# Eight-layer graph kernel: attention probabilities turned by VectorE and the DMA queue instead of TensorE, with a new order of calls

**Trace summary.** How to read it: one execution, slowest core, us unless ns; L and a number is a source line. 1 busy time by engine, 2 the same in 40 slices (tenths; PEclk the granted TensorE clock), 3 DMA queues, 4 the chain that set the end, 5 groups by cost and what they waited for, 6 DMA issues and landing times.

```text
span 410.0 us, 9489 instructions; the slowest of 8 cores (404.3 to 410.0 us)
## 1 busy us (share of the span) xinstructions
PE 386.5 (94%) x3170; PEld 356.0 (87%) x3170; DVE 308.0 (75%) x1165; ACT 232.5 (57%) x721; POOL 211.6 (52%) x335
## 2 busy tenths in 40 slices
PE   6799999999999999999999999999999999999770
PEld 6789999988998999899988889998999999989650
DVE  2363867668878877996999988867765845788996
ACT  3368897848614724413638967947863544445342
POOL 2202040627417755566578673662663551756885
PEclk9899999999999999999999999889999999999995
DMA  7995050100310000310002422010010000000012
GB/s 171 241 141 155 10 145 29 58 2 13 115 49 2 1 2 2 116 58 2 2 2 59 96 80 60 2 58 2 3 58 2 2 14 1 14 2 21 21 38 78
DMA packets 15216, 19.75 MB, mean 48 GB/s; under 512 B 1344, under 2 KB 15168, under 8 KB 15168
## 3 DMA queue, kind: packets, MB, share of 16 engines
q1 hardware_dynamic: 15168, 19.14, 17.8%
HBM read 17.57 MB, written 1.57 MB: 47 GB/s over the span
## 4 chain that ended last, share of the span: by engine, by line
PE 81%; DVE 6%; DMA 3%; ACT 2%; issue 2%; POOL 2%; SPq 1%; DVEq 0%; ACTq 0%; POOLq 0%
PE psum L103 20%; PE psum L105 18%; PE psum L104 18%; PE psum L661 5%; PE psum L570 5%; PE psum L584 3%; PE psum L559 3%; DMA v_bias<-in_L_gnn_bv_dram 3%; PE psum L631 3%; PE psum L623 2%; PE psum L718 2%; PE psum L511 1%; ACT probs L1178 1%; DMA edge<-in_adjT_dram 1%; PE psum L593 1%
## 5 line engine op out<-in xcount | busy, mean ns | idle before, releaser
L1178 ACT ACTIVATE probs<-scores,neg_max 128x128 f32<-128x128 f32 x192 | 74.3, 393 | 10.9 <-DVE neg_max L1715 10.9
L103 PE MATMUL psum<-high,hT_low 128*128 128x384 f32 x192 | 69.2, 360 | 0.3 <-ACT linear L1285 0.3
L105 PE MATMUL psum<-high,hT_high 128*128 128x384 f32 x192 | 64.7, 337 | 0.0
L104 PE MATMUL psum<-low,hT_high 128*128 128x384 f32 x192 | 64.7, 337 | 0.0
L1715 DVE CUSTOM_DVE_ANT_0 scores<-psum,edge_bias 128x128 f32<-128x128 f32 x192 | 43.0, 285 | 6.5 <-PE psum L559 3.9
L103 PE MATMUL psum<-xT_high,low 128*128 128x256 f32 x144 | 43.0, 298 | 2.0 <-DVE low L1659 1.1
L2787 POOL TENSOR_TENSOR z<-z,gain 128x384 f32<-128x384 f32 x28 | 30.1, 1075 | 27.6 <-DVE z L1891 21.3
L103 PE MATMUL psum<-hT_high,low 128*128 128x256 f32 x144 | 42.5, 295 | 0.6 <-DVE hT_low L1897 0.6
L105 PE MATMUL psum<-xT_high,high 128*128 128x256 f32 x144 | 41.4, 287 | 0.0
L104 PE MATMUL psum<-xT_low,high 128*128 128x256 f32 x144 | 41.3, 287 | 0.0
L105 PE MATMUL psum<-hT_high,high 128*128 128x256 f32 x144 | 40.5, 281 | 0.0
(11 more groups left out here) (160 smaller groups left out, 1125.5 us busy)
## 6 DMA issues: line engine op xcount, KB each, us to landing
out_dram<-x SPq DMA_DIRECT2D x8, 192.0 KB, 1.9
x<-in_x_dram SPq DMA_DIRECT2D x1, 1152.0 KB, 14.1
raw<-in_L_gnn_WlT_dram SPq DMA_DIRECT2D x2, 576.0 KB, 6.6
raw<-in_L_gnn_WsT_dram SPq DMA_DIRECT2D x2, 576.0 KB, 6.2
raw<-in_L_gnn_WrT_dram SPq DMA_DIRECT2D x2, 576.0 KB, 5.0
raw<-in_L_gnn_W_leftT_dram SPq DMA_DIRECT2D x2, 576.0 KB, 3.9
raw<-in_L_gnn_W_rightT_dram SPq DMA_DIRECT2D x2, 576.0 KB, 4.0
raw<-in_L_gnn_W_linT_dram SPq DMA_DIRECT2D x2, 576.0 KB, 5.4
```

The costliest lines, as they stand in the source:

```text
L103: pe.matmul(out, sl, mh, start=(i == 0), stop=False)
L104: pe.matmul(out, sh, ml, start=False, stop=False)
L105: last = pe.matmul(out, sh, mh, start=False, stop=(i == n - 1))
L1178: ins = act.activation(core.probs[:, g, pos, :], core.scores[:, g, pos, :], ACT.Exp, scale=-1.0, bias=core.neg_max[:, g, pos:pos + 1], acc ...
```

**Timings so far.**

| what | value |
|---|---|
| time, median of 3 runs | 411.24 us (410.86 to 411.99) |
| profiled execution, its own time | 411.72 us |
| its slowest core, span shown here | 410.0 us (cores: 404.3 to 410.0) |
| TensorE matmuls, busy | 386.5 us (94%), 3170 instructions |
| VectorE, busy | 308.0 us (75%), 1165 instructions |
| ScalarE, busy | 232.5 us (57%), 721 instructions |
| GpSimd, busy | 211.6 us (52%), 335 instructions |
| DMA, mean over the span | 48 GB/s |

**Task.**

```python
def L0(x, adj):                       # L2 is the same in form, with adj added twice and Wo behind it
    q, k, v = heads(x @ Wq + bq), heads(x @ Wk + bk), heads(x @ Wv + bv)
    scores = einsum('bhqd,bhkd->bhqk', q, k) / sqrt(HD) + beta * adj_e
    scores = where(adj_e > 0, scores, -9e15)
    probs = softmax(scores, -1)
    return einsum('bhqk,bhkd->bhqd', probs, v)

def L1_layer(h):                      # two of these; L3 is alike, with left and right scores
    u = einsum('bid,bjd->bij', h, h) / temper
    delta = softmax(u, -1) * adj
    attn = delta / (delta.sum(-1) + 1e-10)
    ctx = (attn * upper) @ (h @ wl.T + b_l) + diag(attn) * (h @ ws.T + b_s) + (attn * lower) @ (h @ wr.T + b_r)
    return relu((ctx - ctx.mean(-1)) / sqrt(ctx.var(-1) + eps) * g + beta)

x = layernorm(x + L0(x, adj))
x = layernorm(x + L1(x, adj))
x = layernorm(x + L2(x, adj, adj))
x = layernorm(x + L3(x, adj))
```

**Patch.** The probabilities lie in SBUF as blocks of 32 keys (`KB` = 4 blocks of `HD` = 32) by head. VectorE transposes 32x32 blocks in place, four heads in one instruction of 128x512. Then SyncE issues 16 transfers a graph, one for each pair of partition block and key block, which carry the blocks to their places in the buffer that held the scores (`turned_place`). TensorE's transposes and ScalarE's copies of them are gone. Eviction of the next pair's scores into that buffer now waits for this pair's product.

Beside that, the inverse of the attention sum is folded into the variance and the standard deviation of the norms, so that several operations on single columns go from VectorE and GpSimd. Three small loads move from SyncE's to ScalarE's queue, 11 more warm-up matmuls stand at the start, the loads are issued in another order, and the calls of all engines are put in a new order.

```diff
+def turned_place(core, g):
+
+    return core.scores[:, g, :, :].rearrange("p h q -> p (h q)").rearrange("p (a h q) -> p a h q", a=KB, h=H)
+
...
+    def move_probs(k, g):
+
+        sp.wait_ge(core.probs_turned, 6 * k + 3 * g + 3)
+        turned = turned_place(core, g)
+        for a in range(KB):
+            for b in range(KB):
+                sp.dma_start(turned[b * HD:(b + 1) * HD, a, :, :], core.probs[a * HD:(a + 1) * HD, g, b, :, :]).then_inc(
+                    core.probs_moved[g], 16)
...
+    load_x(1, 1, 2)
+    load_x(0, 0, 1)
+    load_first(0)
+    load_first(1)
+    load_first(2)
+    load_matrix(1)
+    load_adj(0, 0, 2)
+    load_matrix(2)
+    load_x(2, 2, 8)
+    load_v_bias(0)
+    load_matrix(3)
+    load_adj(1, 2, 8)
+    load_matrix(4)
+    load_v_bias(1)
+    move_probs(0, 0)
+    move_probs(0, 1)
+    load_matrix(5)
+    load_rows1(0)
+    load_adjT(0)
+    load_rows1(1)
+    move_probs(1, 0)
+    move_probs(1, 1)
...
-WARM_UPS = 6, 3
+WARM_UPS = 6, 14
...
-    def transpose_probs(k, g, b):
-        if k < PAIRS:
-            pe.wait_ge(core.probs_ready, 6 * k + 3 * g + b + 1)
-        else:
-            pe.wait_ge(core.probs_scaled, 6 * (k - PAIRS) + 3 * g + b + 1)
-        banks.claim(b, core.pT_ready, 6 * k + 3 * g + b + 1)
-        for i in range(4):
-            mm = pe.transpose(ps[:, b, i * P:(i + 1) * P], core.probs[:, g, 4 * b + i, :], ident[:, :])
-        mm.then_inc(core.pT_done, 1)
...
     def heads_product(k, g):
 
         pe.wait_ge(core.v_ready, 2 * k + g + 1)
         bank = bank_pv(k, g)
-        pe.wait_ge(core.pT_ready, 6 * k + 3 * g + 3)
+        pe.wait_ge(core.probs_moved[g], 16 * KB * KB * (k + 1))
         if k < PAIRS:
             banks.claim(bank, core.heads_ready, 2 * k + g + 1)
         else:
             banks.claim(bank, core.oT_low_ready, 2 * (k - PAIRS) + g + 1)
+        turned = turned_place(core, g)
         for c in range(CH):
             for i in range(HC):
                 mm = pe.matmul(ps[i * HD:(i + 1) * HD, bank, c * P:(c + 1) * P], core.v[:, g, HC * c + i, :],
-                               core.probs[:, g, CH * i + c, :], start=True, stop=True)
+                               turned[:, :, CH * i + c, :], start=True, stop=True)
         mm.then_inc(core.pv_done, 1)
...
     warm_up(0)
     pe.wait_ge(core.consts, IDENTITY_READY)
 
 
+    warm_up(1)
     transpose_x(0, 0)
     transpose_x(0, 1)
-    warm_up(1)
     project_q(0, 0)
     project_q(0, 1)
     project_q(0, 2)
     project_k(0, 0)
     project_k(0, 1)
     project_k(0, 2)
+    head_scores(0, 0)
     project_v(0, 0)
-    head_scores(0, 0)
-    project_v(0, 1)
+    head_scores(0, 1)
     transpose_x(1, 0)
     transpose_x(1, 1)
-    head_scores(0, 1)
+    project_v(0, 1)
     project_k(1, 0)
-    project_k(1, 1)
-    transpose_probs(0, 0, 0)
-    transpose_probs(0, 0, 1)
-    transpose_probs(0, 0, 2)
     project_q(1, 0)
     project_q(1, 1)
     project_q(1, 2)
-    transpose_probs(0, 1, 0)
-    transpose_probs(0, 1, 1)
-    heads_product(0, 0)
+    project_k(1, 1)
     project_k(1, 2)
-    turn_heads(0, 0)
-    transpose_probs(0, 1, 2)
     project_v(1, 0)
-    heads_product(0, 1)
-    project_v(1, 1)
-    turn_heads(0, 1)
     transpose_x(2, 0)
     transpose_x(2, 1)
+    heads_product(0, 0)
+    project_v(1, 1)
+    turn_heads(0, 0)
+    heads_product(0, 1)
+    turn_heads(0, 1)
+    head_scores(1, 0)
...
+    def load_small_rows():
+
+        act.dma_start(core.q_bias[:, :], a["L0_gnn_bq"]).then_inc(core.small_rows_loaded, 16)
+        act.dma_start(core.k_bias[:, :], a["L0_gnn_bk"]).then_inc(core.small_rows_loaded, 16)
+        act.dma_start(core.beta[:, :], row(a["L0_gnn_beta"], 1)).then_inc(core.small_rows_loaded, 16)
...
-            act.wait_ge(core.pv_done, 2 * (k - 1) + g + 1)
+            act.wait_ge(core.probs_moved[g], 16 * KB * KB * k)
         if k > 1 and b == 0:
             if k < PAIRS + 2:
                 act.wait_ge(core.heads_ready, 2 * (k - 2) + g + 1)
             else:
                 act.wait_ge(core.row_scale_ready, 2 * (k - 2 - PAIRS) + g + 1)
         for pos in range(4 * b, 4 * b + 4):
-            ins = act.activation(core.probs[:, g, pos, :], core.scores[:, g, pos, :], ACT.Exp, scale=-1.0,
+            ins = act.activation(core.probs[:, g, :, pos, :],
+                                 core.scores[:, g, pos, :].rearrange("p (n q) -> p n q", n=KB), ACT.Exp, scale=-1.0,
                                  bias=core.neg_max[:, g, pos:pos + 1],
                                  accum_out=core.row_sum[:, k % 2, g, pos:pos + 1])
         ins.then_inc(core.probs_ready, 1)
-
-    def probs_out(k, g, b):
-
-        act.wait_ge(core.pT_done, 6 * k + 3 * g + b + 1)
-        act.activation(core.probs[:, g, 4 * b:4 * b + 4, :].rearrange("p h q -> p (h q)"), ps[:, b, :],
-                       ACT.Copy).then_inc(core.pT_ready, 1)
...
-                dve.wait_ge(core.probs_ready, 6 * (k - 1) + 3 * g + 3)
-            if k > PAIRS:
-                chain.wait(("largest", k - 1, g))
+                dve.wait_ge(core.pv_done, 2 * (k - 1) + g + 1)
...
+    def turn_probs(k, g, b):
+        if k < PAIRS:
+            dve.wait_ge(core.probs_ready, 6 * k + 3 * g + b + 1)
+        else:
+            dve.wait_ge(core.probs_scaled, 6 * (k - PAIRS) + 3 * g + b + 1)
+        four = core.probs[:, g, :, 4 * b:4 * b + 4, :]
+        dve.transpose(four, four).then_inc(core.probs_turned, 1)
...
-        chain.done(dve.reciprocal(core.inv[:, s, one], core.den[:, s, one]), ("inv", k, s, g))
-
-    def inverse_squared(k, s, g):
-        one = slice(g, g + 1)
-        chain.wait(("inv", k, s, g))
-        dve.tensor_tensor(core.inv_squared[:, s, one], core.inv[:, s, one], core.inv[:, s, one], ALU.mult).then_inc(
-            core.inv_ready[s], 1)
+        dve.tensor_scalar(core.den_eps[:, s, one], core.den[:, s, one], core.den[:, s, one], DIGCN_EPS, ALU.mult,
+                          ALU.mult).then_inc(core.den_ready[s], 1)
...
     def z_variance(k, s, g):
         chain.wait(("ln_stats", k, s, g))
-        chain.done(dve.bn_aggr(out=core.ln_mv[:, s, g, :], in_=core.ln_stats[:, s, g, :]), ("ln_mv", k, s, g))
-        chain.wait(("ln_mv", k, s, g))
-        dve.tensor_scalar(core.ln_var[:, s, g:g + 1], core.ln_mv[:, s, g, 1:2], core.inv_squared[:, s, g:g + 1],
-                          DIGCN_EPS, ALU.mult, ALU.add).then_inc(core.var_ready[s], 1)
+        dve.bn_aggr(out=core.ln_mv[:, s, g, :], in_=core.ln_stats[:, s, g, :]).then_inc(core.var_ready[s], 1)
...
-        chain.done(dve.tensor_scalar(core.den[:, s, one], core.delta_sum[:, s, one], SUM_EPS, None, ALU.add), ("den", k, s, g))
-        chain.wait(("den", k, s, g))
-        chain.done(dve.reciprocal(core.inv[:, s, one], core.den[:, s, one]), ("inv", k, s, g))
-
-    def inverse_squared3(k, s, g):
-        one = slice(g, g + 1)
-        chain.wait(("inv", k, s, g))
-        chain.done(dve.tensor_tensor(core.inv_squared[:, s, one], core.inv[:, s, one], core.inv[:, s, one], ALU.mult),
-                   ("inv2", k, s, g))
+        chain.done(dve.tensor_scalar(core.den_eps[:, s, one], core.delta_sum[:, s, one], SUM_EPS, SIGMA_EPS, ALU.add,
+                                     ALU.mult), ("den", k, s, g))
...
-        chain.wait(("inv2", k, s, g))
-        chain.wait(("ln_mv", k, s, g))
-        dve.tensor_scalar(core.ln_var[:, s, g:g + 1], core.ln_mv[:, s, g, 1:2], core.inv_squared[:, s, g:g + 1], None,
-                          ALU.mult).then_inc(core.var_ready[s], 1)
+        dve.bn_aggr(out=core.ln_mv[:, s, g, :], in_=core.ln_stats[:, s, g, :]).then_inc(core.var_ready[s], 1)
...
-        chain.done(dve.tensor_scalar(core.sigma_eps[:, s, one], core.ln_pow[:, s, one], UNBIASED, SIGMA_EPS, ALU.mult,
-                                     ALU.add), ("sigma_eps", k, s, g))
+        chain.wait(("den", k, s, g))
+        chain.done(dve.tensor_scalar(core.sigma_eps[:, s, one], core.ln_pow[:, s, one], UNBIASED, core.den_eps[:, s, one],
+                                     ALU.mult, ALU.add), ("sigma_eps", k, s, g))
         chain.wait(("sigma_eps", k, s, g))
-        chain.done(dve.reciprocal(core.sigma_inv[:, s, one], core.sigma_eps[:, s, one]), ("sigma_inv", k, s, g))
-        chain.wait(("sigma_inv", k, s, g))
-        chain.done(dve.tensor_tensor(core.ln_scale[:, s, one], core.sigma_inv[:, s, one], core.inv[:, s, one], ALU.mult),
-                   ("ln_scale", k, s, g))
+        chain.done(dve.reciprocal(core.ln_scale[:, s, one], core.sigma_eps[:, s, one]), ("ln_scale", k, s, g))
...
-        four = core.probs[:, g, 4 * b:4 * b + 4, :]
-        pool.tensor_tensor(four, four, spread(core.row_scale[:, g, 4 * b:4 * b + 4], [P, 4, P]), ALU.mult).then_inc(
-            core.probs_scaled, 1)
+        four = core.probs[:, g, :, 4 * b:4 * b + 4, :]
+        scales = core.row_scale[:, g, 4 * b:4 * b + 4].rearrange("p (a n o) -> p a n o", a=1, o=1)
```

(396 more changed lines are left out.)

1281 lines of the change are left out of this document (526 added, 755 removed).

**Outcome.** New time over old: 1.0897, so slower.

| what | before | after |
|---|---|---|
| time, median | 411.06 us (409.75 to 412.11, 6 runs) | 448.3 us (446.53 to 449.58, 6 runs) |
| ratio to before, 95% interval | | 1.0897 [1.0864, 1.0929] |
| profiled execution: time, span of its slowest core | 411.72, 410.0 us | 448.42, 446.7 us |
| TensorE matmuls, busy | 386.5 us, 3170 instructions | 384.8 us, 3000 instructions |
| TensorE not busy (span less busy) | 23.5 us | 61.9 us |

A forecast was written before the change was run, and what follows sets the result against it. TensorE was taken to bound the kernel: 411.2 - 26.3 (transposes) + 8 (new idle time in the first pairs) + 1 (removed time not on the chain) - 1 (start and tail) = about 393 us, range 383 to 406.

The forecast's parts named there:

- TensorE bounds the kernel: Where the change acts, TensorE holds 81% of the chain of waits and is busy nine tenths in nearly every slice.
- The removed transposes are worth 26.3 us less a few: On TensorE, 192 transposes of 26.3 us busy time go; 1 us added back for removed time not on the chain.
- The forecast's own reading of the chain of waits: Transposes of the probabilities are 5% of TensorE's chain of waits, about 20 us.
- VectorE's turns take 685 ns each and stay behind TensorE: 48 turns of 128x512 on VectorE, estimated 33 us, raise it from 75% to 83% at most, behind TensorE.
- A graph's transfers last about 9 us: On the queue, 16 issues of 0.43 us plus 1.9 us landing a graph, where transposes and copies took 3.3 us.
- That latency is covered in the middle, and costs 8 us of idle time in the first pairs: Other TensorE work hides the transfers except in the first pairs, where little but the next projections is ready: 8 us idle.
- The start and the tail give back perhaps 1 us: At start and tail, the loads' order and shorter norm chains save perhaps 1 us together.
- The strongest way to slower: Backed-up queue: issues at 1.5 us, a graph's move 26 us, TensorE waits 3 us for each graph, near 435 us; slower 0.08.

**Why the prediction was wrong.**

The main cause: 16 transfers a graph, issued one after another on one queue, reach the product too late for the place that it has in TensorE's order. Forecast was 393 us (383 to 406); measured were 448.3 us, 1.0897 times the time before. With the transfers alone taken out, the changed kernel took 409.1 us; with 8 instead of 16 a graph 413.3 us; with 16 of a quarter of the bytes 446.3 us. So the issues made the loss, and not the bytes or VectorE's turns. Three terms of the forecast's sum failed: the cost of the transfers' latency, the worth of the removed transposes, and the rest of the change. The last two alone put the time outside the range: without any transfer it was 409.1 us.

The parts of the outcome, from ratios to the kernel before, times 411 us:

| step | us |
|---|---|
| transposes and copies gone, old order, nothing in their place | -10.3 |
| new order, loads, warm-ups, shorter norm operations | +7.6 |
| VectorE's turns, measured without the transfers | about +0.5, within the uncertainty |
| the transfers | +39 |

Point by point:

- **TensorE bounds the kernel.** Right. That made the wait in front of the product so dear: TensorE works its calls in order, and while it waits there, what stands behind waits too.
- **The removed transposes are worth 26.3 us less a few.** Wrong in size. Without transposes, in the old order and with nothing in their place, the kernel took 399.7 us, 10.3 us less. The forecast's own reading of the chain of waits, about 20 us, was nearer than the busy time that it put into the sum. The busy time of a group of matmuls counts each one to its end, while the next one has long begun. These rows of the timeline of the kernel before show it (start us, duration us; L570 are the transposes, L103 and L584 the products behind them):

```profile
29.65 1.47 PE L570 MATMUL psum<-ident,probs 128*128 128x128 f32 x12
30.88 0.36 PE L103 MATMUL psum<-xT_high,low 128*128 128x256 f32 x1
...
34.17 1.03 PE L570 MATMUL psum<-ident,probs 128*128 128x128 f32 x8
35.13 0.86 PE L584 MATMUL psum<-probs,v 128*32 128x128 f32 x24
```

  From the first transpose to the next matmul it is 1.23 us for 12 and 0.96 us for 8, 0.11 us each, so by estimate 21 us for 192; with them gone TensorE's busy time fell by 18.5 us. New idle time of 6.4 us ate a part of that. The Trainium skill, page "Perfetto Trace Analysis", section "Identifying the Most-Contended Engine", says that the busy share of matmuls is not a good measure of how close one is to the roofline, because pipelined instructions look smaller in the trace. In this trace a group's busy time is a poor measure too, but it looks larger: the row has 26.3 us, and 18.5 us went with the group.
- **VectorE's turns take 685 ns each and stay behind TensorE.** Right: 692 ns, 32.3 us in all, and without them the kernel took 408.1 us against 409.1 us.
- **A graph's transfers last about 9 us.** They took a quarter more. One issue took 0.61 us in a row and not 0.43, and the product started 1.4 us after the last: 11.2 us for an undisturbed graph. In the first pair the second graph also stood in line behind the first, and its issues ended 21 us after the first graph's began. The forecast set the 9 us beside 3.3 us of busy time for the old way, which is no latency: in the kernel before, a product started 3.8 to 24.0 us after the last exponential of its graph.
- **That latency is covered in the middle, and costs 8 us of idle time in the first pairs.** This step failed, and it is the largest miss. TensorE waited in front of 12 of the 16 products, through both attention stretches, for 31.4 us in all: about 15 us in the first two pairs, 4 us in the other two of the first attention layer and 12 us in the second layer. The order has room for eight transfers a graph (2.3 us of idle time with them) and not for sixteen; what does not fit delays the product, and with it the next pair, whose scores stand behind it in TensorE's list. The forecast set the length of a transfer beside the work at hand in general, and did not go through TensorE's new list to see what stands between a pair's scores and its product.
- **The start and the tail give back perhaps 1 us.** This term failed too. With transfers and turns both gone the changed kernel took 408.1 us, while the old kernel without its transposes took 399.7 us: new order, loads, warm-ups and shorter norm operations together cost 7.6 us. Which of them it is stays open.
- **What the idle time does to the clock** was not in the sum. For the same 3000 instructions TensorE was busy 384.8 us with the transfers and 375.4 us without. In the stretch from 60 to 100 us the granted clock was 0.87 with them and 1.00 without: part of the matmuls ran at 1.2 GHz and not at 2.4, during and after waits for the product. Busy time times mean granted clock is by estimate the same in both, 361 us (384.8 x 0.937) and 362 us (375.4 x 0.964), so the clock accounts for the 9.4 us of busy time. It goes with the waits and not with the bytes: on the slowest cores the clock was 0.933 with a quarter of the bytes, whose product waited 30.5 us, and 0.969 with half of the transfers, whose product waited 2.3 us. How much of the 39 us the lower clock alone would have cost is not shown.
- **The strongest way to slower** was named, a wait of TensorE of 3 us a graph, ending near 435 us. The wait came, 31.4 / 16 = 2.0 us a graph. But its condition was wrong: it needs no backed-up queue. The issues took 0.575 us in the median, and that was enough. That 435 us lies near the measured time is in part luck: 16 waits of 3 us are too many, and the rest of the change, the transposes' small worth and the clock were not in it.

The lower clock stands in these rows (us, busy us and instructions of TensorE, its weight loads, VectorE, ScalarE and GpSimd, then the granted clock, DMA share and GB/s), the first with the transfers and the second without:

```profile
60.00:100.00 40.00, 30.00 (x256) 27.33 (x257) 24.00 (x113) 20.46 (x86) 7.89 (x10) 0.87 0.45 104
```

```profile
60.00:100.00 40.00, 39.08 (x344) 35.36 (x343) 31.82 (x115) 23.48 (x84) 15.51 (x23) 1.00 0.10 31
```

TensorE gets 256 instructions done in that stretch with the transfers and 344 without.

**What to carry to other kernels.**

Work moved from the bounding engine to a queue is paid for in latency, and with an engine that runs its calls in order the question is whether the consumer's place in the list leaves room: count issues times the time of one in a row, add the landing, and hold it against the work that stands between producer and consumer, stage by stage. While they fit, the transfers are cheap (about 4 us for 8 a graph, in one run); what does not fit stops the bounding engine, and its clock was lower as well (39 us for 16). And take the worth of removed matmuls from the distance of their starts and not from their busy time, and expect less, as their removal uncovers idle time: here the busy time was 26.3 us, the distance of starts 21 us, and the gain 10.3 us.

**What was unexpected of the hardware.**

- An issue of a transfer from SBUF to SBUF took the same for 12 KB (0.591 us in the median) as for 48 KB (0.575 us), and about 0.61 us apart in a row; the transfer landed in 1.8 to 1.9 us. The Trainium skill, page "DMA: Bandwidth & Descriptors", section "Issuing engines are not separate DMA queues", says that issuing from several engines saves only the time of initiating, which is usually small beside the transfer. Here the measurement decides otherwise: one issue is 0.575 us beside 1.9 us to landing, but 16 in a row are 9.8 of a graph's 11.2 us. Splitting them over two queues was not tried.
- A product of 24 matmuls took 1.51 us where the granted clock was 0.50 (1.2 GHz) and 0.86 us where it was 1.00 (2.4 GHz). The wait just before it does not settle which: after 3.20 us at 88.11 us it took 1.51 us, after 3.35 us at 262.64 us it took 0.86 us. These rows give the stretch, its length, the product's busy us and instructions, the granted clock, DMA share and GB/s:

```profile
88.11:89.60 1.49, 1.49 (x24) 0.50 0.88 257
262.64:263.50 0.86, 0.86 (x24) 1.00 0.52 171
```
